# Loads of expert weights moved between stages, and unread products before the routing, in a fused tower of attention and eight experts

## The diff under test

Expert 2's load also waits until the second half of the tokens is transposed and split for the second layer's input, and expert 4's until the last mix of the second layer. Expert 6's load is issued after the loads of the first two slots; its rounding joins that of expert 7 in the loop, in slots 1 to 4 instead of 2 and 3. In FRONT expert 4's split goes behind the last routing wave. TensorE runs products whose results nothing reads, each of 512 columns: 2, 2, 4 and 6 ahead of four small stages and 20 ahead of the first slot. The spread of the bias by slot moves from before the loop into it, blank rows go five to three between the queues instead of four to four, and GpSimd adds half of the answers at the end.

```diff
@@ -56,6 +56,10 @@
 WAVES = ((0, GT), (GT, 2), (GT + 2, 2))
 LAST = len(WAVES) - 1
+IDLE = {"proj.1.1.0": 2, "proj.1.1.1": 2, "gate.1": 4, "gate.2": 6}
+IDLE_SLOTS = 20
 FRONT = """
     tok.0.0 add.0.0 tok.0.1 rows.0 tok.1.0 add.0.1 ln.0.0 turn.0.0 low.0 add.1.0 tok.1.1 lift.0.0 add.1.1
     qk.0.0.0 v.0.0.0 qk.0.0.1 qk.0.0.2 ln.0.1 qk.0.0.3 turn.0.1 qk.0.0.4 v.0.0.1 low.2 score.0.0 lift.0.1
...
@@ -68,10 +72,10 @@
     turn.2.1 mix.1.2 lift.2.1 post.2.1 mix.1.3 lowd.3.0 qk.1.1.0 norm.1.1 lowd.3.1 turn.3.0 lift.3.0 qk.1.1.1
     qk.1.1.2 lowd.3.2 proj.1.0.0 high.4 proj.1.0.1 qk.1.1.3 ln.4.0 qk.1.1.4 v.1.1.0 turn.4.0 lowd.4.0 score.1.2
     lift.4.0 soft.1.4 v.1.1.1 score.1.3 soft.1.5 lowd.4.1 flip.1.2 high.5 mix.1.4 mix.1.5 lowd.4.2 lowd.5.0
-    soft.1.6 lowd.5.1 soft.1.7 norm.1.2 flip.1.3 gate.0 mix.1.6 lowd.5.2 turn.3.1.0 lift.3.1.0 route.0 high.6
-    mix.1.7 scat.0 norm.1.3 rest.2 rest.3 proj.1.1.0 turn.3.1.1 lift.3.1.1 ln.4.1.0 proj.1.1.1 turn.4.1.0 scat.1
-    lift.4.1.0 ln.4.1.1 rest.0 rest.1 gate.1 turn.4.1.1 lowd.6.0 lift.4.1.1 route.1 scat.2 lowd.6.1 scat.3 gate.2
-    keep.0 high.7 lowd.6.2 route.2 bias.0 keep.1 bias.1 high.8 lowd.7.0 scat.4 lowd.7.1 scat.5 owner.0 hold.0
+    soft.1.6 lowd.5.1 soft.1.7 norm.1.2 flip.1.3 lowd.5.2 gate.0 mix.1.6 turn.3.1.0 lift.3.1.0 route.0 mix.1.7
+    scat.0 norm.1.3 rest.2 rest.3 proj.1.1.0 turn.3.1.1 lift.3.1.1 ln.4.1.0 proj.1.1.1 turn.4.1.0 scat.1
+    lift.4.1.0 high.6 ln.4.1.1 rest.0 rest.1 gate.1 turn.4.1.1 scat.2 lift.4.1.1 route.1 scat.3 gate.2 keep.0
+    route.2 lowd.6.0 lowd.6.1 lowd.6.2 bias.0 keep.1 high.7 bias.1 owner.0 scat.4 lowd.7.0 lowd.7.1 scat.5 hold.0
     lowd.7.2 scat.6 scat.7
 """
...
@@ -125,7 +129,10 @@
 LOOP_LOWS = 2
-LOOP_HIGH = (2, 3)
+LOOP_HIGH = (1, 2, 3, 4)
+LOOP_LOW = (2, 3, 4, 4, 5, 6)
+SP_EMPTIES = 5
 DIRECT = 3
...
@@ -392,14 +399,21 @@
             sp.wait_ge(ring_full, RING["tok", 1, 1] + 1)
             load_expert(0)
             load_expert(1)
-            for e in range(2, 7):
+            for e in range(2, EXPERTS - LOOP_LOWS):
                 sp.wait_ge(exp_lo, LOW_PARTS * (e - 1))
+                if e == 2:
+                    sp.wait_ge(xt_ready, XT[1, 1] + 1)
+                elif e == 4:
+                    sp.wait_ge(mix_full, TILES)
                 load_expert(e)
-            empty_rows(sp, range(0, EXPERTS // 2))
+            empty_rows(sp, range(0, SP_EMPTIES))
             sp.wait_ge(preset, 16 * (EXPERTS + 1))
             sp.wait_ge(scattered, 16 * 2 * TILES)
             load_slots(0)
             load_slots(1)
+            sp.wait_ge(exp_lo, LOW_PARTS * (EXPERTS - 3))
+            load_expert(EXPERTS - 2)
             for t in range(2, SLOT_TILES):
                 sp.wait_ge(xg_turned, t - 1)
                 sp.wait_ge(xg_noted, 2 * t - 2)
...
@@ -537,6 +551,16 @@
                     round_hidden(k - 1)
                 if 2 <= k < SENT + 2:
                     send_answers(k - 2)
+            added = 0
+            for p in range(TILES // PAIR // 2, TILES // PAIR):
+                pool.wait_ge(ld_y[p], 32)
+                s = slice(2 * p, 2 * p + 2)
+                for k in range(2):
+                    if k:
+                        pool.wait_ge(pool_added, added)
+                    nc.gpsimd.tensor_tensor(R[:, s, :], R[:, s, :], final[:, k, s, :], ALU.add).then_inc(pool_added, 1)
+                    added += 1
         def split_expert_hi(act, e, *layers):
...
@@ -665,7 +689,7 @@
                     split_expert_hi(act, stage[1] - 2)
                 elif stage == ("route", LAST):
                     act.wait_ge(setup, 13)
-                    empty_rows(act, range(EXPERTS // 2, EXPERTS))
+                    empty_rows(act, range(SP_EMPTIES, EXPERTS))
                 elif kind == "gate":
                     w = stage[1]
                     first, n = WAVES[w]
...
@@ -689,7 +713,8 @@
                 if k >= 1:
                     gelu(k - 1)
                 if k in LOOP_HIGH:
-                    split_expert_hi(act, EXPERTS - 1, LOOP_HIGH.index(k))
+                    i = LOOP_HIGH.index(k)
+                    split_expert_hi(act, EXPERTS - LOOP_LOWS + i // 2, i % 2)
         @block.vector
         def _(dve):
...
@@ -941,12 +966,6 @@
                                                  number[:, 0:EXPERTS].unsqueeze(1).to_broadcast(spread), ALU.mult))
                     link(nc.vector.tensor_reduce(owner_f[:, :], from_[:, :, :], AX_X, ALU.add))
                     nc.vector.tensor_copy(owner_at[:, 0:MORE], owner_f[:, :]).then_inc(owner_ready, 1)
-                    dve.wait_ge(ld_bias, 32)
-                    link(nc.vector.tensor_tensor(
-                        b1_all[:, :, :, :], b1c[:, :, :].rearrange("p e c -> p c e").unsqueeze(1)
-                        .to_broadcast([P, MORE, HC, EXPERTS]),
-                        owner[:, :, :].unsqueeze(2).to_broadcast([P, MORE, HC, EXPERTS]), ALU.mult))
-                    nc.vector.tensor_reduce(b1_more[:, :, :], b1_all[:, :, :, :], AX_X, ALU.add).then_inc(owner_ready, 1)
                 elif kind == "hold":
                     for p in range(TILES // PAIR):
...
@@ -1027,6 +1046,19 @@
                     s = slice(half * HALFH, (half + 1) * HALFH)
                     nc.vector.tensor_tensor(h_lo[:, b, s], h32[:, s], h_hi[:, b, s].bitcast(F32), ALU.subtract) \
                         .then_inc(h_ready, 1)
+            def more_bias(step):
+                if step == 0:
+                    dve.wait_ge(ld_bias, 32)
+                    dve.wait_ge(owner_ready, 1)
+                    nc.vector.tensor_tensor(
+                        b1_all[:, :, :, :], b1c[:, :, :].rearrange("p e c -> p c e").unsqueeze(1)
+                        .to_broadcast([P, MORE, HC, EXPERTS]),
+                        owner[:, :, :].unsqueeze(2).to_broadcast([P, MORE, HC, EXPERTS]), ALU.mult).then_inc(spread_made, 1)
+                else:
+                    dve.wait_ge(spread_made, 1)
+                    nc.vector.tensor_reduce(b1_more[:, :, :], b1_all[:, :, :, :], AX_X, ALU.add).then_inc(owner_ready, 1)
             lift_slots(0)
             lift_slots(1)
...
@@ -1046,14 +1078,17 @@
                     place_answer(k)
                 if k == SLOT_TILES - 1:
                     add_answers(0)
-                    add_answers(1)
                 if SENT + 3 <= k < SLOT_TILES + 1:
                     place_answer(k - 1)
-                if 1 <= k <= LOW_PARTS * LOOP_LOWS:
-                    split_expert_lo(EXPERTS - LOOP_LOWS + (k - 1) // LOW_PARTS, (k - 1) % LOW_PARTS)
-            add_answers(2)
-            add_answers(3)
+                    add_answers(1)
+                if k < 2:
+                    more_bias(k)
+                for i in range(LOW_PARTS * LOOP_LOWS):
+                    if LOOP_LOW[i] == k:
+                        split_expert_lo(EXPERTS - LOOP_LOWS + i // LOW_PARTS, i % LOW_PARTS)
             for p in range(TILES // PAIR):
+                if p == TILES // PAIR // 2:
+                    dve.wait_ge(pool_added, TILES // PAIR)
                 dve.wait_ge(given, DIRECT - 1 + p + 1)
                 nc.vector.tensor_tensor(R[:, 2 * p:2 * p + 2, :], pair_view(psum[:, SUM_BANKS[p], :], D),
                                         R[:, 2 * p:2 * p + 2, :], ALU.add).then_inc(summed, 1)
...
@@ -1088,9 +1123,18 @@
                                                skip_group_check=bias is not None)
                 ins.then_inc(ring_full, 1)
+            def idle(n, bank):
+                pe.wait_ge(exp_lo, LOW_PARTS)
+                for _ in range(n):
+                    nc.tensor.matmul(bank, ones[:, :], weights(0, 0, 512), start=True, stop=True)
             pe.wait_ge(ld_tok, 16)
             for stage in ORDER:
                 kind = stage[0]
+                unread = IDLE.get(".".join(str(x) for x in stage), 0)
+                if unread:
+                    idle(unread, take_ring((*stage, 0) if kind == "gate" else stage))
                 if kind == "tok":
                     _, g, p = stage
                     t = g * GT + 2 * p
...
@@ -1345,6 +1389,8 @@
                         ins.then_inc(given, 1)
             experts = list(range(EXPERTS))
+            ring_read(pe, ("route", LAST))
+            idle(IDLE_SLOTS, ring_bank(("route", LAST)))
             turn_slots(0)
             turn_slots(1)
             for k in range(SLOT_TILES + 2):
```

More of the change, by code:

```diff
@@ L314, in vit_moe_kernel @@
         ends_ready = sem("ends_ready")
-        owner_ready = sem("owner_ready")
+        owner_ready, spread_made = sem("owner_ready"), sem("spread_made")
         ld_xg = [sem("ld_xg0"), sem("ld_xg1")]
@@ L328, in vit_moe_kernel @@
         ld_y = [sem(f"ld_y{p}") for p in range(TILES // PAIR)]
-        summed, stored = sem("summed"), sem("stored")
+        summed, stored, pool_added = sem("summed"), sem("stored"), sem("pool_added")
         def ring_bank(key):
```

## The program it belongs to

```python
h = tok(x)                                    # (64, 16, 192)
h = h + attn(layernorm(h))                    # 12 heads of 16
y = layernorm(h)                              # then the block:
x = y + proj(attention(norm1(y)))
xn2 = norm2(x)                                # T = 1024 rows of 192
top_vals, top_idx = top_k(xn2 @ w_gate, 2)    # 2 of 8 experts per token
moe = sum over e: gate[:, e] * (gelu(xn2 @ W1[e] + b1[e]) @ W2[e] + b2[e])   # hidden 768
h = h + x + moe
```

## Baseline

| | before |
|---|---|
| time of the profiled execution, us | 309.24 |
| its span, us | 307.5 |
| mean granted clock of TensorE (1 is full) | 0.867 |
| PE busy | 255.5 us, 83% |
| DVE busy | 217.5 us, 71% |
| ACT busy | 134.7 us, 44% |
| POOL busy | 103.8 us, 34% |
| scatters of rows, one at a time on POOL | 16, mean 1131 ns |

### One profiled run, no edit

One profiled execution on the slowest core, in us unless ns is written; L12 is line 12 of the kernel. 1 busy time (PEld: TensorE's weight loads), 2 busy tenths in 40 slices (PEclk: granted clock), 3 DMA queues, 4 the chain that ended last, 5 costly groups with the idle time before them and its releaser, 6 DMA issues. The chain is left out here.

```text
span 307.5 us, 9653 instructions
## 1 busy us (share of the span) xinstructions
PE 255.5 (83%) x3844; PEld 235.2 (76%) x3844; DVE 217.5 (71%) x497; ACT 134.7 (44%) x311; POOL 103.8 (34%) x208
## 2 busy tenths in 40 slices
PE   1999959988779689959766736999999999999864
PEld 1997857976568578759755635999999999988754
DVE  0388653768447667996679992699977677767876
ACT  1233442444622246441311452885576556754400
POOL 4011000020000101000256721466888687887400
PEclk9999965999859669965796555999999999999989
DMA  7997400000500005040611676211122112210423
GB/s 256 406 396 280 182 4 4 2 4 2 182 4 2 4 2 181 3 176 11 217 36 72 200 270 221 85 43 56 44 64 64 51 44 64 65 31 28 127 93 102
DMA packets 15035, 31.37 MB, mean 102 GB/s; under 512 B 2056, under 2 KB 11856, under 8 KB 13968
## 3 DMA queue, kind: packets, MB, share of 16 engines
q1 hardware_dynamic: 12112, 23.67, 22.5%
q0 software_dynamic: 1728, 4.20, 3.9%
q10 hardware_dynamic: 1152, 2.90, 2.5%
HBM read 22.95 MB, written 7.81 MB: 100 GB/s over the span
## 5 line engine op out<-in xcount | busy, mean ns | idle before, releaser
L1323 PE MATMUL psum<-wr,h_hi 128*128 (+1 forms) x138 | 43.3, 375 | 5.3 <-DVE y_out L988 4.3
L452 POOL TENSOR_TENSOR rstd<-var_eps,minus_half 128x4 f32<-128x4 f32 (+2 forms) x7 | 7.8, 1112 | 116.4 <-DVE var_eps L721 68.9
L1294 PE MATMUL psum<-wr,xg_hi 128*128 (+1 forms) x138 | 40.6, 348 | 0.0
L1325 PE MATMUL psum<-wr,h_lo 128*128 (+1 forms) x138 | 34.9, 253 | 0.0
L1294 PE MATMUL psum<-wr,xg_lo 128*128 (+1 forms) x92 | 31.5, 342 | 0.0
L1323 PEld LDWEIGHTS psum<-wr,h_hi 128*128 128x128 f32 x138 | 26.2, 190 | 6.5 <-issue 6.4
L1028 DVE TENSOR_TENSOR h_lo<-h,h_hi 128x384 fp32r<-128x384 f32 x46 | 26.8, 619 | 5.7 <-POOL h_hi L506 5.5
L1197 PE MATMUL psum<-V,St 32*32 32x17 f32 x1536 | 20.7, 198 | 11.9 <-issue 11.2
L528 POOL DMA_INDIRECT xs<-X,slots x16 | 18.1, 1131 | 32.8 <-DVE X L917 28.8
L1197 PEld LDWEIGHTS psum<-V,St 32*32 32x32 f32 x1536 | 18.8, 130 | 12.9 <-issue 11.7
L515 POOL DMA_INDIRECT ys<-y_out,slot_row x20 | 23.0, 1152 | 11.4 <-DVE y_out L988 5.4
(11 more groups left out here) (189 smaller groups left out, 644.9 us busy)
## 6 DMA issues: line engine op xcount, KB each, us to landing
raw_e<-in_w_exp SPq DMA_DIRECT2D x7, 1344.0 KB, 6.8
xg<-xs SPq DMA_DIRECT2D x23, 136.0 KB, 2.1
patches<-in_xT SPq DMA_DIRECT2D x3, 768.0 KB, 10.9
raw_small<-in_wqkv SPq DMA_DIRECT2D x2, 896.0 KB, 8.7
ys<-blank SPq DMA_DIRECT2D x1, 1536.0 KB, 11.6
final<-ys SPq DMA_DIRECT2D x8, 192.0 KB, 3.8
raw_e<-in_w_exp ACTq DMA_DIRECT2D x1, 1344.0 KB, 6.2
patches<-in_xT SPq DMA_DIRECT2D x2, 384.0 KB, 5.9
```

Source lines behind the costliest of these rows:

```text
L1294: ins = nc.tensor.matmul(o, x[:, b, s], w_cols(e, part * HID + half * HALFH, HALFH), start=(j == 0), stop=(j == 4))
L1323: nc.tensor.matmul(acc[:, 0:2 * D], h_hi[:, b, s], w_cols(e, at, 2 * D), start=(c == 0), stop=False, skip_group_check=True)
L1325: ins = nc.tensor.matmul(acc[:, 0:D], h_lo[:, b, s], w_cols(e, at, D), start=False, stop=(c == HC - 1), skip_group_check=True)
```

## On the chip

Change in run time: -2.9%.

The changed kernel takes 301.73 us, the median of four executions (300.5 to 302.77), against 311.46 us for the kernel before; the ratio is 0.9709, with a 95% interval from 0.9655 to 0.9762, so it is about 9 us faster. In later runs, beside other runs of before, it took 303.5 us (302.47 to 304.09), a ratio of 0.9779 (0.9679 to 0.9878).

What follows compares the result with a forecast made beforehand. Bounds: TensorE running out of instructions in small attention products while expert loads pass, then the token rows' way behind the routing. Gains less 1.5 us made about 9.5 us in all: 300.5 us, range 296 to 305.

Steps and rivals of the forecast that it cites:

- Expert 2's load: Second layer's scores, stopped 3.48 us: moving the load into the large projections should give back about 3 us.
- Expert 4's load: A mix of the second layer, stopped 2.21 us as the load passes: moving it gives about 1.5 us.
- A third of one split leaving VectorE ahead of the second routing wave: Ahead of the second routing wave: a third of expert 4's split, 0.95 us, leaves VectorE, worth about 1 us.
- Expert 6's load behind the first slots: Behind the routing: the load shares the DMA engines with the scatters; moving it saves about 2.5 us of the landing.
- The twenty unread products: Before the first slot: they raise the clock; up products take 3.26 us, the next slot's 1.77; 1 to 2 back.
- that risk: Before the first slot: unread products ending after the slots land give part of their 1 to 2 us away.
- 1.5 us were taken off: Slots: ScalarE rounds two experts in four successive slots, VectorE may be last ready for the first slot; 1.5 us lost.
- Four additions moved to GpSimd: At the end: GpSimd takes four of VectorE's additions, 0.57 us each, worth about 1.5 us.

## Looking back

### Why the prediction was right, and where its steps were not

The forecast was 300.5 us, in a range from 296 to 305, with 0.88 on faster by over 1%. The kernel took 301.73 us against 311.46. The total held, in part by luck: two of its steps gave back little or nothing, one seems to have given more than forecast, and 2.4 us of the gain lie in a stretch where no run shows which part of the change made them.

The main cause of the gain that the runs show is that the loads of two experts no longer pass while TensorE needs its next instructions for many small products. With expert 2's load alone put back, TensorE stopped for 3.99 us in the scores of the second layer, where it stops for 0.62 and 0.89 us in two profiles of the changed kernel. The instructions that it stopped for came in a DMA packet of 16,384 bytes that began 0.11 us after the scores began in the changed kernel and 3.38 us after, behind the load's 128 packets, with the load put back. From the first expert's load to the end of that stop it takes 58.0 to 59.7 us in all eight profiles with the load held, and 60.9 to 62.0 us in the three without: 2.7 us by the means. By the means of two profiles of each kernel, the stop in the scores fell by 2.7 us and the one in the mix, where expert 4's load passed, by 1.4: together 4.1 of the 8.4 us by which these profiles differ.

A second cause, less sure in size, is the order of VectorE's work. With the splits of experts 3 and 4 alone put back between the gates, the kernel's time against the kernel before went from a ratio of 0.9779 (0.9679 to 0.9878) to 0.9902 (0.984 to 0.9963), some 4 us with intervals that just overlap; its profile lost 2.4 us between the ninth scatter and the ninth slot. With any one of these parts put back, the ratio to the kernel before stays under 1. The hold of expert 2's load put alone into the kernel before shortened its stretch but not, beyond the measurement's uncertainty, the whole (ratio 1.0004, 0.9939 to 1.007): TensorE then stopped for 5.41 us at expert 4's load.

- Expert 2's load, forecast at 3 us: right, in cause and size. The forecast said that TensorE runs out of instructions while the load passes, and the packets show it.
- Expert 4's load, forecast at 1.5 us: right in kind, but its stop was read too short. Undone, the stop in the mix takes 4.29 us, held 1.55 to 2.75 us; in two more profiles with this load early, of the kernel before and of the kernel before with expert 2's load held, it takes 4.84 and 5.41 us. The 2.21 us read before were a chance: that time the packet of instructions began when only 8 of the load's 128 packets had. The kernel's ratio with it undone, 0.9866, does not stand clear of 0.9779.
- A third of one split leaving VectorE ahead of the second routing wave, forecast at 1 us: in the wrong place, and probably too small. With the four moved splits put back the stretch ahead of the ninth scatter hardly changed (27.7 us against 27.2 and 27.5). Behind it, the blank rows began 4.69 us after the ninth scatter instead of 2.98, and the first slot's load 4.02 us after the last scatter instead of 2.48.
- Expert 6's load behind the first slots, forecast to save about 2.5 us: the way from the last scatter to the first slot's load fell by 3.4 us, from 5.92 to 2.48, but nearly all of it was given back. From the last scatter to the ninth slot it takes 43.2 us before and 42.5 after, by the means of two profiles each. The third slot's rows, now behind two expert loads, took 5.67 us and stopped TensorE for 1.48 us, in the second profile for 2.29. That the moved load would hold these rows was not foreseen. Nor did the load share the DMA engines with the last scatter in the way that was read: in the kernel before its last packet ended at 177.87 us, the last scatter was issued at 178.19, and what was still under way were the blank rows, issued from 172.63 us on, whose first packet began only at 176.70 us, as the load ended.
- The twenty unread products, forecast to give back 1 to 2 us through the clock: the first slot's up products ran at a granted clock of 1.00 and took 2.0 us until the next slot's began, against 3.2 before, where the clock was 0.57. But the rows of the first slot were noted at 175.00 us and the unread products kept TensorE until 176.66; in the second profile the rows were noted at 177.03 and TensorE was kept until 179.53. The forecast had named that risk, and it took the gain back.
- Against this 1.5 us were taken off for ScalarE's rounding of two experts in four slots and for VectorE being last. From the third slot to the ninth it took 26.3 us before and 27.1 after, 0.8 us more; but the one kind of wait of TensorE that the traces show there is 0.9 us (0.4 in the second profile) for VectorE, which does two parts of a split in one slot, and none for ScalarE.
- Four additions moved to GpSimd, forecast to save 1.5 us: wrong. The end, from the first load of answers on, takes 19.7 us before and 19.8 after, by the means of two profiles; with the additions back on VectorE it takes 17.72. GpSimd needs 5.10 us for four additions that VectorE does in 2.33, and in that time VectorE's own instructions are held: a rounding takes 1.12 us instead of 0.26, a comparison 2.02 instead of 1.22. The Trainium skill's page "SBUF — State Buffer", section "Who interferes with whom", states that VectorE and GpSimd share one pair of ports, and that when both need it whoever comes second waits. The trace agrees, with the 1.12 against 0.26 us.

What stays open: the worth of the unread products (a ratio of 0.9793 without them, with an interval that overlaps those of the changed kernel, 0.9709 and 0.9779), and whether expert 6's place is worth anything in the end: with its load back the ratio is 0.9802, again with an interval that overlaps, and the trace shows a loss of 0.9 us behind the scatters. Open is also what shortened the stretch from the stop of the mix to the ninth scatter, 30.6 and 28.8 us in two profiles of the kernel before and 27.5 and 27.2 in two of the changed kernel: with expert 4's load, the splits or the unread products undone it takes 28.0, 27.7 and 28.3 us, and up to 29.0 in kernels that are the same there. The clock's chances lie there too: 12 us at half clock in one profile of the kernel before, about 3 in the other.

### What to carry to other kernels

A load of weights that nothing waits for is not free: put it where TensorE has few, large products, and look in the rows of the small ones for idle time that is put down to "issue". When a transfer is moved out of one wait, look at what will be issued right behind it, for the wait moves there; here the third slot paid for the first. Before work is given from VectorE to GpSimd, count what VectorE does in that time, and read a stage from more than one profile when its stops vary.

### What the hardware showed that was not expected

TensorE stops at the same two instructions in every profile, with 45 of 128 products left in the scores and 16 left in the mix, load or no load: for 0.34 to 1.25 us and 1.55 to 2.75 us with no load beside them, 3.36 to 3.99 and (but for the one of 2.21) 4.29 to 5.41 us with one. The trace's packets show the fetch of instructions behind them. The page of the kernel before lists its queue:

```profile
q8 instruction: 31, 0.51, 0.7%
```

These are packets of 16,384 bytes. In all eleven profiles, every stop of TensorE that is put down to "issue" up to the routing, 112 in all, ends 1.18 to 1.60 us after such a packet has ended. The packet of the stop in the scores begins between 0.23 us before and 0.66 us after these scores begin when no load passes, and 3.03 to 3.38 us after when one does. The packet of the stop in the mix begins 1.04 to 1.59 us after the 128 products ahead of that stop begin without a load, and 3.89 to 4.58 us after with one, except in the stop of 2.21 us (1.19 us). In the delayed cases at least 113 of the load's 128 packets had begun by then, in that one 8. That packets wait for each other within the single DMA engines is inferred from this; the trace does not tell the engines apart. The Trainium skill's page "Runtime: NRT & Kernel Launch", section "Instruction fetch mechanics", states that an engine's sequencer fetches its instructions in blocks of 16 KiB through a DMA queue of its own, and that the cost of a block's boundary is mostly hidden. The packets agree with the blocks; that the cost is hidden does not agree with these stops, and the measurement decides.

Scatters and blank rows meet the same. In the kernel before, the rows of the scatter issued at 171.06 us began to move 0.3 us later; those of the three scatters issued at 172.72 to 175.54, while expert 6's load passed, began to move only at 176.51. From the last scatter to the first slot's load it takes 2.47 to 2.51 us in six profiles with no load of an expert near it, and 4.02 once, behind late blank rows. With expert 6's load put back ahead of the last scatter it takes 6.01 us: the scatter was issued at 174.15 us, and the load's packets ran until 179.39. In the three profiles with the load where the kernel before has it, 5.92 to 6.20 us, the load had ended 0.03 to 0.3 us before the last scatter, but the blank rows that it had held back were still being written.
